# Two cross attentions: scores ten heads in front of the exponentials, odd jobs at other heads, layer norm's last step on GpSimd

**Profiler page.** One profiled execution on the slowest core, in us unless ns is written; L12 is line 12 of the kernel. 1 busy time (PEld: TensorE's weight loads), 2 busy tenths in 40 slices (PEclk: granted clock), 3 DMA queues, 4 the chain that ended last, 5 costly groups with the idle time before them and its releaser, 6 DMA issues. The chain is left out here.

```text
span 1213.0 us, 26040 instructions
## 1 busy us (share of the span) xinstructions
PE 1001.1 (83%) x8672; PEld 741.1 (61%) x8672; DVE 905.8 (75%) x2066; ACT 606.9 (50%) x1564; POOL 507.6 (42%) x956
## 2 busy tenths in 40 slices
PE   4758899856878737899999999999965787749997
PEld 3546676533555405788888888888842555426665
DVE  2458899625888747889999998998545888738886
ACT  2425555424888712445544444454323888825553
POOL 5347778852334322234434343444322343312332
PEclk8979899966999957999999999999986999979999
DMA  7789999725455270000110010001005455311111
GB/s 136 166 188 197 220 187 178 131 66 131 128 144 139 81 149 19 9 28 27 32 41 27 28 36 27 24 28 31 19 22 143 114 137 139 101 54 36 52 52 44
DMA packets 131543, 106.38 MB, mean 88 GB/s; under 512 B 16176, under 2 KB 124000, under 8 KB 131424
## 3 DMA queue, kind: packets, MB, share of 16 engines
q1 hardware_dynamic: 117952, 93.72, 32.8%
q10 hardware_dynamic: 11504, 8.98, 2.8%
q0 software_dynamic: 1968, 2.16, 1.1%
HBM read 64.97 MB, written 29.43 MB: 78 GB/s over the span
## 5 line engine op out<-in xcount | busy, mean ns | idle before, releaser
L389 DVE TENSOR_REDUCE ca_nm<-ca_p_s 128x2 f32<-128x512 f32 x256 | 168.4, 685 | 46.7 <-PE ca_p_s L298 44.4
L529 ACT ACTIVATE ca_pt<-ca_p_e 128x512 f32<-128x512 f32 x256 | 139.2, 595 | 9.9 <-PE ca_p_e L318 4.1
L318 PE MATMUL ca_p_e<-ca_qs,ca_ks 128*128 128x256 bf16 x512 | 99.8, 277 | 52.2 <-ACT ca_pt L529 50.4
L298 PE MATMUL ca_p_s<-ca_ks,ca_qs 96*128 96x256 bf16 x512 | 103.3, 286 | 34.2 <-DMA ca_ks<-k_stack 34.2
L1886 ACT ACTIVATE la_pq<-la_p_s,la_nm 128x128 f32<-128x128 f32 x256 | 90.4, 367 | 40.1 <-DVE la_nm L1978 40.1
L521 ACT ACTIVATE ca_qs<-ca_p_m 32x1024 bf16<-32x1024 bf16 x64 | 65.0, 1016 | 80.6 <-PE ca_p_m L308 79.8
L61 POOL TENSOR_TENSOR la_kk<-la_lt,one 64x1024 f32<-64x1024 f32 x32 | 60.5, 1890 | 65.8 <-ACT la_lt L1865 64.5
L318 PEld LDWEIGHTS ca_p_e<-ca_qs,ca_ks 128*128 128x128 bf16 x512 | 40.2, 98 | 76.1 <-ACT ca_qs L521 64.2
L298 PEld LDWEIGHTS ca_p_s<-ca_ks,ca_qs 96*128 96x128 bf16 x512 | 50.7, 101 | 46.9 <-DMA ca_ks<-k_stack 35.3
L1870 ACT ACTIVATE la_qq<-la_p_f 128x512 f32<-128x512 f32 x32 | 19.1, 597 | 116.9 <-PE la_p_f L1712 116.9
L61 POOL TENSOR_TENSOR ca_mp<-ca_nm,one 128x8 bf16<-128x8 f32 x64 | 12.8, 200 | 145.7 <-DVE ca_nm L389 145.7
(11 more groups left out here) (264 smaller groups left out, 2764.0 us busy)
## 6 DMA issues: line engine op xcount, KB each, us to landing
sa_qks<-sa_qkp SPq DMA_DIRECT2D x96, 128.0 KB, 5.0
ca_qs<-q_stack SPq DMA_DIRECT2D x32, 384.0 KB, 4.8
ca_ks<-k_stack SPq DMA_DIRECT2D x32, 384.0 KB, 5.6
ca_ct<-in_ctx_t SPq DMA_DIRECT2D x32, 128.0 KB, 5.4
ca_xr<-x_state SPq DMA_DIRECT2D x32, 128.0 KB, 2.1
x_state<-ca_xn SPq DMA_DIRECT2D x32, 128.0 KB, 2.0
k_stack<-sa_cxp SPq DMA_DIRECT2D x16, 192.0 KB, 2.5
q_stack<-sa_parts SPq DMA_DIRECT2D x16, 192.0 KB, 2.3
```

The source lines that it names most:

```text
L298: last = pe.matmul(p_s[n % 3][:, qc, :], QS[b % 3][0:STACK, h, 128 * qc:128 * qc + 128], KS[b % 3][0:STACK, h, :], start=True, stop=True)
L318: last = pe.matmul(p_e[h % 2][:, kc, :], KS[(2 * i + u) % 3][:, h, 128 * kc:128 * kc + 128], QS[(2 * i + u) % 3][:, h, :], start=True, sto ...
L389: dve.tensor_reduce(NM[u][:, h, :], p_s[(H * (2 * i + u) + h) % 3][:, :, :], AX.X, ALU.max, negate=True).then_inc(max_done, 1)
L529: act.activation(PT[h // 4][:, h % 4, :, :], p_e[h % 2][:, :, :], ACT.Exp, scale=SCALE).then_inc(exp_done, 1)
```

**Timings so far.**

| | before |
|---|---|
| time, median of 3 (lowest to highest) | 1210.0 us (1206.27 to 1213.67) |
| the profiled execution: its own time, its span | 1215.05 us, 1213.0 us |
| busy: TensorE, VectorE, ScalarE, GpSimd | 1001.1, 905.8, 606.9, 507.6 us |
| row maxima in the cross attentions (256) | 168.4 us on VectorE |
| exponentials in the cross attentions (256) | 139.2 us on ScalarE |
| copies of the turned maxima (64) | 65.0 us on ScalarE, 80.6 us of idle time before them |

**Task.**

```python
x = layernorm(x + cross(x, ctx, gamma))     # layer 0; the same in layer 1, without gamma

def cross(q, v, gamma):                      # k = v
    qh = q.reshape(16, 8, 16, 256)           # batch, head, row, column
    vh = v.reshape(16, 8, 16, 256)
    qk = einsum('bhdq,bhdl->bhql', qh, vh) / sqrt(16)
    sm = softmax(qk, axis=-1)
    return gamma * einsum('bhql,bhdl->bhdq', sm, vh).reshape(16, 128, 256)
```

**Patch.** The scores run ten heads in front of the exponentials instead of eight (`LEAD`), for which there are four pairs of stacked tiles instead of three. On TensorE the weighing of the second four heads goes from after head 1 to after head 2, that of the first four from after head 5 to after head 7, the turn of the output from head 3 to head 4, and its turn back from head 6 to head 7; the maxima are still turned ahead of heads 2 and 6. ScalarE copies the output after head 2, no longer after head 1 ahead of the maxima's copy. GpSimd works at fixed heads too, and takes over the subtraction and multiplication that end the layer norm. Loads of the stacked tiles are issued three batches ahead.

```diff
-        QS = [sb(f"qs{v}", [128, H, D], BF16) for v in range(3)]
-        KS = [sb(f"ks{v}", [128, H, D], BF16) for v in range(3)]
+        QS = [sb(f"qs{v}", [128, H, D], BF16) for v in range(4)]
+        KS = [sb(f"ks{v}", [128, H, D], BF16) for v in range(4)]
...
+        LEAD = 10
...
         def _(pe):
...
-                    for h in range(H):
-                        if h == 2:
-                            turn_max(i, u, 1)
-                        if h == 6 and later:
-                            turn_max(*later, 0)
-                        shifted(i, u, h)
-                        if later:
-                            scores(*later, h)
-                        if h == 1 and not first:
-                            weigh(b - 1, 1 - u, 1)
-                        if h == 5:
-                            weigh(b, u, 0)
-                        if h == 3 and not first:
-                            turn_out(b - 1)
-                        if h == 6 and not first:
-                            turn_back(b - 1)
+            for n in range(LEAD):
+                scores(n)
+                if n >= 6 and n % 4 == 2 and 4 * (n // 4 - 1) < 2:
+                    turn_max(n // 4 - 1)
+            pe.wait_ge(picks_ready, 4)
+
+            def slot(n):
+                b, h = n // H, n % H
+                if (n + 2) % 4 == 0 and 0 < (n + 2) // 4 < 2 * B:
+                    turn_max((n + 2) // 4)
+                shifted(n)
+                if n + LEAD < H * B:
+                    scores(n + LEAD)
+                if h == 2 and b >= 1:
+                    weigh(b - 1, 1)
+                if h == 7:
+                    weigh(b, 0)
+                if h == 4 and b >= 1:
+                    turn_out(b - 1)
+                if h == 7 and b >= 1:
+                    turn_back(b - 1)
...
         def _(dve):
...
-            def normalise(b, u, i):
-                dve.wait_ge(rstd_steps, 2 * b + 2)
-                wait(dve, xn_stored[u], 16 * i)
-                dve.tensor_scalar(XN[u][:, :], Y[:, :], MV[:, 0:1], RS[:, 1:2], ALU.subtract,
-                                  ALU.mult).then_inc(xn_done, 1)
...
-            for v in range(3):
+            for v in range(4):
                 dve.tensor_copy(KS[v][STACK:128, :, :], sh.picks[STACK:128, :, :]).then_inc(picks_ready, 1)
...
-                    for h in range(H):
-                        if later:
-                            maxima(*later, h)
-                        if h == 0 and has_older(b):
-                            normalise(b - 2, u, i - 1)
-                        if not first:
-                            pi = i if u == 1 else i - 1
-                            if h == 4:
-                                divide(b - 1)
-                            if h == 7:
-                                residual(b - 1, 1 - u, pi)
+            def slot(n):
+                b, h = n // H, n % H
+                if n + LEAD < H * B:
+                    maxima(n + LEAD)
+                if h == 4 and b >= 1:
+                    divide(b - 1)
+                if h == 7 and b >= 1:
+                    residual(b - 1)
...
         def _(pool):
...
+            def normalise(b):
+                pool.wait_ge(rstd_steps, 2 * b + 2)
+                wait(pool, xn_stored[b % 2], 16 * (b // 2))
+                pool.tensor_scalar(XN[b % 2][:, :], Y[:, :], MV[:, 0:1], RS[:, 1:2], ALU.subtract,
+                                   ALU.mult).then_inc(xn_done, 1)
...
+            def slot(n):
+                b, h = n // H, n % H
+                if (n + LEAD) % 4 == 0 and LEAD // 4 <= (n + LEAD) // 4 - 1 < 2 * B:
+                    parts((n + LEAD) // 4 - 1)
+                if h == 3 and 0 < b + 1 < B:
+                    values(b + 1)
+                if h == 3 and real(b - 2):
+                    rstd(b - 2)
+                    normalise(b - 2)
...
         def _(act):
...
-                    for h in range(H):
-                        exps(i, u, h)
-                        if h == 1 and not (isinstance(b, int) and b == 0):
-                            copy_out(b - 1)
-                        if h == 1:
-                            copy_max(i, u, 1)
-                        if h == 5 and later:
-                            copy_max(*later, 0)
+            def slot(n):
+                b, h = n // H, n % H
+                exps(n)
+                if (n + 3) % 4 == 0 and 0 < (n + 3) // 4 < 2 * B:
+                    copy_max((n + 3) // 4)
+                if h == 2 and b >= 1:
+                    copy_out(b - 1)
```

More of the change, by code:

```diff
@@ L207, in cross_attention @@
         p_r = p_t[:, 0].rearrange("p g h c -> p (g h c)")
-        stack_loaded = [sem(f"stack_loaded{v}") for v in range(3)]
+        stack_loaded = [sem(f"stack_loaded{v}") for v in range(4)]
         ct_loaded = [sem(f"ct_loaded{u}") for u in range(2)]
@@ L233, in cross_attention, with real @@
         block = ctx.enter_context(nc.Block())
[L235 to L244, removed]
+        LEAD = 10
+        def real(b):
+            return 0 <= b < B
         @block.sync
@@ L248, in load_stacks @@
             def load_stacks(b):
-                wait(sp, shifted_ready, H * (b - 2))
-                load_stack(sp, QS[b % 3], q_stack, b, stack_loaded[b % 3])
-                load_stack(sp, KS[b % 3], sh.k_stack, b, stack_loaded[b % 3])
+                wait(sp, shifted_ready, H * (b - 3))
+                load_stack(sp, QS[b % 4], q_stack, b, stack_loaded[b % 4])
+                load_stack(sp, KS[b % 4], sh.k_stack, b, stack_loaded[b % 4])
             def load_values(b):
@@ L255, in load_values, with load_residual, store @@
                 sp.dma_start(CT[b % 2][:, :, :], ctx_t_in[b].rearrange("(c p) s -> p c s", p=128)).then_inc(ct_loaded[b % 2], 16)
+            def load_residual(b):
+                wait(sp, ln_steps, 3 * (b - 2) + 1)
+                sp.dma_start(XR[b % 2][:, :], x_in[b]).then_inc(xr_loaded[b % 2], 16)
+            def store(b):
+                wait(sp, xn_done, b + 1)
+                sp.dma_start(x_out[b], XN[b % 2][:, :]).then_inc(xn_stored[b % 2], 16)
             if gamma_in is not None:
@@ L261, in _ @@
             load_stacks(1)
-            sp.dma_start(XR[0][:, :], x_in[0]).then_inc(xr_loaded[0], 16)
+            load_residual(0)
             load_values(1)
[L265 to L284, removed]
+            load_stacks(2)
+            for b in range(B):
+                if real(b + 3):
+                    load_stacks(b + 3)
+                if real(b + 2):
+                    load_values(b + 2)
+                if real(b + 1):
+                    load_residual(b + 1)
+                if real(b - 2):
+                    store(b - 2)
+            store(B - 2)
+            store(B - 1)
             for u in range(2):
@@ L289, in _, with scores @@
         def _(pe):
-            def scores(i, u, h):
-                n = H * (2 * i + u) + h
-                b = 2 * i + u
+            def scores(n):
+                b, h = n // H, n % H
                 if h == 0:
-                    pe.wait_ge(stack_loaded[b % 3], 32 * (b // 3 + 1))
+                    pe.wait_ge(stack_loaded[b % 4], 32 * (b // 4 + 1))
                 wait(pe, max_done, n - 2)
                 for qc in range(2):
-                    last = pe.matmul(p_s[n % 3][:, qc, :], QS[b % 3][0:STACK, h, 128 * qc:128 * qc + 128],
-                                     KS[b % 3][0:STACK, h, :], start=True, stop=True)
+                    last = pe.matmul(p_s[n % 3][:, qc, :], QS[b % 4][0:STACK, h, 128 * qc:128 * qc + 128],
+                                     KS[b % 4][0:STACK, h, :], start=True, stop=True)
@@ L300, in scores, with turn_max @@
                 last.then_inc(scores_ready, 1)
[L302 to L306, removed]
+            def turn_max(m):
+                pe.wait_ge(part_steps, 4 * m + 4)
+                wait(pe, mt_copied, m - 1)
                 for qc in range(2):
-                    last = pe.transpose(p_m[:, g, 128 * qc:128 * qc + 128], MP[:, g, qc, :], sh.identb[:, :])
+                    last = pe.transpose(p_m[:, m % 2, 128 * qc:128 * qc + 128], MP[:, m % 2, qc, :], sh.identb[:, :])
@@ L309, in turn_max, with shifted @@
                 last.then_inc(mt_ready, 1)
-            def shifted(i, u, h):
-                n = H * (2 * i + u) + h
+            def shifted(n):
+                b, h = n // H, n % H
                 if h % 4 == 0:
-                    pe.wait_ge(mt_copied, 2 * (2 * i + u) + h // 4 + 1)
+                    pe.wait_ge(mt_copied, n // 4 + 1)
                 wait(pe, exp_done, n - 1)
                 for kc in range(2):
-                    last = pe.matmul(p_e[h % 2][:, kc, :], KS[(2 * i + u) % 3][:, h, 128 * kc:128 * kc + 128],
-                                     QS[(2 * i + u) % 3][:, h, :], start=True, stop=True)
+                    last = pe.matmul(p_e[n % 2][:, kc, :], KS[b % 4][:, h, 128 * kc:128 * kc + 128],
```

(148 more changed lines are left out.)

**Effect.** Change in run time: -3.4%.

| | before | after |
|---|---|---|
| time, median (lowest to highest) | 1210.73 us (1206.27 to 1213.67) | 1170.75 us (1165.98 to 1171.42) |
| ratio, 95% interval | | 0.9656 (0.9618 to 0.9694) |
| the profiled execution: its own time, its span | 1215.05 us, 1213.0 us | 1170.44 us, 1168.7 us |
| one batch in a steady stretch | 8.57 us | 7.10 us |

What follows compares the result with a forecast made beforehand. ScalarE, VectorE and TensorE, at 6.8 to 7.1 us of work and waiting for each other, bound a step of 7.8 us, down from 8.57: 24 us less over 32 batches, against some 3 us at the ends; 1189 us, between 1174 and 1202.

Steps and rivals of the forecast that it cites:

- the two waits and where they come from: Cross attention: ScalarE's 0.80 us for turned maxima and 0.60 us for weighted values, behind TensorE's weighing, should largely go.
- the residual waits between the engines: Steady step: three engines at 6.8 to 7.1 us still wait for each other, above all at head 7; step 7.8 us.
- the lead: Cross attention's scores: the change lets them run two heads further ahead; no time of its own was given.
- the relief of VectorE: Layer norm's last step, 0.41 us with 0.33 us idle before each, leaves VectorE, which then needs 6.8 us per step.
- The ends: Each stage starts two heads and one tile copy later, ends with a 0.90 us GpSimd pass; some 3 us for both.
- The rival: VectorE's division, waiting at head 4, starves the scores' buffers: step 8.7 us, time near 1217 us; slower given 0.03.

**Why the time fell further than predicted.**

**The main cause.** The prediction was 1189 us, between 1174 and 1202; the measured time was 1170.75. In a cross attention ScalarE had 7.1 us of work per batch in a step of 8.57, and waited 0.80 and 0.60 us for results that TensorE, in program order, made behind 16 weighing matmuls of 1.07 us. The new order turns the maxima ahead of the weighing and copies the output a head later. Two heads more of lead let GpSimd's split of the maxima be ready when the earlier turn comes. The step became 7.10 us, with no wait of ScalarE left. The full gain needs both parts:

| | lead of 8 heads | lead of 10 heads |
|---|---|---|
| old order | 1212.84 us (the kernel before) | 1215.09 us |
| new order | 1196.54 us (normalisation on VectorE), 1197.54 us (on GpSimd) | 1167.12 us (on VectorE), 1170.75 us (on GpSimd, the change) |

The order alone is worth 16 us, the lead alone nothing, both 40 to 46 us (the change itself was timed beside 1210.73 us of the kernel before, the others beside 1212.84). That matmuls start and complete in program order is also stated by the Trainium skill, "PSUM — Partial Sum Buffer", section "Engine vs sequencer instructions"; the trace agrees: in the kernel before, a split that ended at 361.17 us was turned only at 362.23 us, behind the 16 matmuls issued at 361.23. With the old order put back, 0.79 and 0.60 us of waiting returned although every other part of the change stayed.

**Right: the two waits and where they come from.** The prediction named 0.80 and 0.60 us of ScalarE's waits, behind TensorE's weighing, as the gain, and they are gone in the kernel after. One detail was misread: the 0.80 us wait was placed at the turn at head 2. The four exponentials after a copy without a wait are those of heads 2 to 5, so it belongs to the turn at head 6, behind the weighing of the same batch; the 0.60 us belongs to the copy of the output after head 1. The same misreading called the two exponentials from which the step was taken the first of their batches; they are those of head 2, one step apart all the same.

**Wrong: the residual waits between the engines.** The prediction held that three engines at 6.8 to 7.1 us of work, joined by two or three PSUM tiles, would still wait for each other, and took a step of 7.8 us. That added 0.7 us to ScalarE's own 7.12, with no row behind it, and it is the term that failed: the step is 7.10 us, with TensorE busy for 7.02 and VectorE for 6.73 of it, and ScalarE does not wait, at head 7 or elsewhere. For 32 batches 0.7 us are 22 us, more than the whole miss of 18 us (1189 - 1170.75). Without the longer lead the allowance would have been too small rather than too large: the step was 7.99 us with the change at a lead of eight heads, and 8.13 us with the order alone. Those waits begin at the turn of the maxima, for GpSimd's split, which the prediction did not name; the lead removes them.

**Right in direction, unexplained: the lead.** The prediction named it beside the order, and put no time on it. It held that in the kernel before the weighing (L329) alone delayed the turn (L308), since the split (L486) was done. The split was only just done:

```profile
360.97 0.20 POOL L486 TENSOR_TENSOR ca_mp<-ca_nr,ca_mp 128x8 bf16<-128x8 f32 x1
...
362.23 0.28 PE L308 MATMUL ca_p_m<-identb,ca_mp 128*128 128x128 bf16 x2
...
365.25 0.20 POOL L486 TENSOR_TENSOR ca_mp<-ca_nr,ca_mp 128x8 bf16<-128x8 f32 x1
...
365.30 1.07 PE L329 MATMUL ca_p_o<-ca_pt,ca_va 128*32 128x256 f32 x16
...
366.30 0.28 PE L308 MATMUL ca_p_m<-identb,ca_mp 128*128 128x128 bf16 x2
```

One split ended 0.06 us before its weighing began (at 361.23 us), the other 0.15 us after. Put ahead of the weighing, the turn had no slack left: with the order alone TensorE stood still for 0.95 us at one of a batch's two turns. With the lead the splits end 0.91 and 0.40 us before their turns.

**Wrong, but free of cost: the relief of VectorE.** The move of the normalisation to GpSimd was counted as needed, with its 0.41 us, for VectorE to come under ScalarE. With the normalisation back on VectorE the time is 1167.12 us; VectorE then has 6.91 us of work in a step of 7.09.

**The ends.** Some 3 us were taken for both stages, for a later start (two heads, one tile copy) and a GpSimd pass of 0.90 us at the end. The 2.4 us measured come near that by luck. The start cost nothing: from the first scores to the first exponentials it is 6.6 us in both kernels, since the additional tile copy runs while TensorE waits for its first stacked tiles, and the two heads of scores while ScalarE copies the first maxima. Each stage's end grew by 1.2 us: 0.8 are GpSimd's pass, 1.23 us instead of 0.41, and the other 0.4 are there too with the order alone (12.1 us instead of 11.7).

**The rival.** That the division, waiting for the turned output, would starve the scores' buffers and lengthen the step to 8.7 us did not happen: the step is 7.10 us, and in the kernel after VectorE has no wait before the division in the steady stretch.

**What to carry to other kernels.**

When an engine that nears its own work time waits on an in-order neighbour, look at which unrelated job is queued ahead of the awaited one, and take the slack of the awaited job's own inputs at its new place: moving it forward by 1.07 us here used up a slack of 1.06 us at one turn and 0.85 at the other, and only a longer lead restored it. If all waits of the limiting engine can be named and each has a remedy, the largest of the engines' own work is the estimate to start from (here 7.12 us, and the step became 7.10); an allowance for unnamed waits needs a row behind it. A job moved off an engine that had 0.2 us of a step to spare bought nothing here.

**What the runs showed of the hardware that was not expected.**

GpSimd took 1.23 us for the subtraction and multiplication of 128 x 256 fp32 elements by per-partition scalars, three times VectorE's 0.41 us and more than its own product of a tensor of that size with ones (the copy of the values), 0.75 us in the same kernel.

That copy took 0.90 us (median of 32) in the kernel before, where it starts 0.12 us after VectorE's normalisation, and 0.74 to 0.76 us in all the other kernels of this study, where it doesn't coincide with it. With the normalisation on VectorE after head 5, it is the first step of the split that stretches, from 0.20 to 0.30 us, and it too starts within VectorE's 0.40 us:

```profile
369.17 0.40 DVE L409 TENSOR_SCALAR ca_xn<-ca_y,ca_mv,ca_rstd 128x256 f32<-128x256 f32 x1
369.33 0.30 POOL L61 TENSOR_TENSOR ca_mp<-ca_nm,one 128x8 bf16<-128x8 f32 x1 [0.73 <-DVE ca_nm L375]
...
373.18 0.20 POOL L61 TENSOR_TENSOR ca_mp<-ca_nm,one 128x8 bf16<-128x8 f32 x1 [2.71 <-DVE ca_nm L375]
```

The Trainium skill, "SBUF — State Buffer", section "Who interferes with whom", says that VectorE's scalar operation in a two-port mode and a GpSimd instruction exclude each other for the whole instruction. The trace agrees in so far as GpSimd's instruction is longer where the two overlap; the delay is smaller than the overlap, though (0.15 us for an overlap of 0.29, 0.10 for 0.24), as far as spans on GpSimd can be trusted. Whether VectorE ran in such a mode no run shows. With the normalisation on VectorE the stretched step comes in every batch, and the kernel was not slower for it (1167.12 us).
